# The split of an expert's weights begun three tiles ahead of its first tile

## The chip, the cores and the metric

The kernel runs on one core of one Trainium2 chip. The metric is device time in microseconds (us), the median of three runs. PE is TensorE, PEld its weight loads, DVE VectorE, ACT ScalarE, POOL GpSimd and SP SyncE. L1456 is line 1456 of the kernel before.

## The reference

One transformer layer on 2 x 1024 tokens of 512 channels, all in float32: a layer norm with adaptive scale and shift, linear attention with 16 heads, a gated residual, a second norm, and a mixture of experts with 32 routed experts (4 for each token) and a shared one. Only the routed part matters here:

```python
scores = jnp.sqrt(jax.nn.softplus(logits))
_, idx = jax.lax.top_k(scores + expert_bias, K)            # K = 4 of 32 experts
topv = jnp.take_along_axis(scores, idx, axis=1)
topv = topv / (topv.sum(axis=-1, keepdims=True) + 1e-20)
def body(acc, xs):                                         # for each of the 32 experts
    wg, wu, wd, p = xs
    return (acc + p[:, None] * _clamped_swiglu(flat, wg, wu, wd), None)
```

The inputs are fixed, so the number of tokens of each expert is fixed too. Counted in tiles of 128 rows, rounded up, experts 0 to 31 have 4 3 3 2 3 2 2 2 1 1 2 4 2 2 3 3 2 2 4 3 2 2 2 3 2 3 2 4 3 2 2 2 tiles, 79 in all, and the kernel runs 80 (an even number).

## The kernel before

Attention and routing come first, then the routed experts, in a loop over tiles of 128 (token, expert) pairs sorted by expert. Each tile gathers its 128 rows from DRAM (POOL, L479), transposes them (PE, L956), multiplies them by the gate and up weights of its expert (PE, L1003 to L1006), clips (DVE, L1495), applies silu (ACT, L724), gates (DVE, L1499), transposes the activations (PE, L1030), multiplies them by the down weights (PE, L1043 to L1047), scales the result (ACT, L720) and adds it into DRAM by an indirect scatter (POOL, L500).

PE multiplies float32 as three products of a rounded high part and a rest: high x high, high x rest and rest x high. So the weights of each expert, 3072 numbers on each of 128 partitions, must be split before its first tile. This split comes in two halves of 1536 numbers. For each half ACT writes the rounded copy into `hi_ring` (`split_hi`, L679), then DVE writes the rest in place into `w_big` (`split_lo`, L1456). PE waits ahead of each tile until both halves of its expert are done (`w_ready`, L1009). The weights lie in a ring of four slots; SP loads expert e into its slot once the last tile of expert e - 4 is through its products (`ring_step`, L361), and says so to ACT (`arrived`).

The order on each engine is written out by hand, and each engine works its list in order. One tile is one `step` on ACT (L729) and on DVE (L1506), and one `tile` on PE (L990). ACT's step t does: the high part of the activations of tile t - 1 (L713), the high part of the rows of tile t + 1 (L675), then the halves of weights that are due, then silu of tile t, then the scaled output of tile t - 1, which waits for an earlier scatter. DVE's step t does: the rest of the activations of tile t - 1 (L1503), the clip, the gating, the rest of the rows of tile t + 1 (L1449), two small copies that POOL's next gather waits for (L1443, L1445), then the halves that are due. POOL gathers for tile t + 2 and scatters tile t - 2 in turn.

Which halves are due is read from a small table, `etab[0, 1, t]`: the expert whose split begins at tile t, or 0. Its first half is done in step t and its second half in step t + 1. Where two experts begin in consecutive steps, one step holds two halves:

```python
for begun, part_ in ((before, 1), (e, 0)):
    if begun is not None:
        with ve.If(begun != 0):
            split_lo(begun, (begun & (RING - 1)) * EW, part_)
```

DVE builds the table while the shared expert runs (`tile_tables`, L1418). In it `ex` is the expert of each tile and `nxt` marks the first tile of each expert. Before the change the entry at the first tile of expert e is e + 2 (`AHEAD` is 2); experts 0 and 1 are split ahead of the loop.

Of the kernel before, what the change touches and what calls it, by code (L numbers as in the profile page):

```python
# [17 lines left out]
ALU = mybir.AluOpType  # L18
# [3 lines left out]
P = 128  # L22
# [10 lines left out]
NE, K, I = 32, 4, 256  # L33
# [6 lines left out]
MAXT = (TOK * K + NE * P) // P  # L40
# [14 lines left out]
def layer(nc, x, wq, wk, wv, wo, router, bias, gate, up, down, sgate, sup, sdown, c, wmod, out):  # L55
    with ExitStack() as ctx:
        place = {}

        def sb(name, shape, dt=F32):
            place[name] = nc.sbuf_base  # L60
            return ctx.enter_context(nc.sbuf_tensor(name, shape, dt))
# [46 lines left out]
        cnt = sb("cnt", [P, 4, NE])  # L108
# [5 lines left out]
        etab = sb("etab", [1, 2, TABW], I32)  # L114
        tend_i = sb("tend_i", [1, NE + 2], I32)

        ps = ctx.enter_context(nc.psum_tensor("ps", [P, 8, 512], F32))
# [56 lines left out]
        AHEAD = 2  # L174
# [5 lines left out]
        rt = w_flat[:, EW:EW + 6 * D].rearrange("p (a t e) -> p a t e", a=6, e=NE)  # L180
# [87 lines left out]
        for i in range(NT + 2):  # L268
            if 1 <= i <= NT:
                tnum["a", i - 1] = len(tnum)  # L270
            if i in R_AT and R_AT[i][1] < 2:
                g, n = R_AT[i]
# [807 lines left out]
        def _(ve):  # L1080
            count = [0]

            def link(*ins):

                for i in ins:
                    count[0] += 1
                    i.then_inc(dve_step, 1)
                ve.wait_ge(dve_step, count[0])
# [181 lines left out]
            for i in range(NT + 2):  # L1270
# [16 lines left out]
                if 1 <= i <= NT:  # L1287

                    t = i - 1
# [5 lines left out]
                if i >= 2:  # L1295
                    t = i - 2
                    n = number["wo", t]
# [120 lines left out]
            def tile_tables():  # L1418

                tables = rt[0:1, 1].rearrange("p t e -> p (t e)")  # L1420
                ex, needs, nxt = (tables[:, n * P:n * P + MAXT] for n in range(3))
                ve.wait_ge(ended_row, 1)
                link(ve.tensor_copy(needs, ps[0:1, 5, 0:MAXT]), ve.memset(etab[:, :, :], 0), ve.memset(nxt[:, 0:1], 1.0))
                link(ve.tensor_scalar(ex, needs, float(NE - 1), None, ALU.min))

                link(ve.tensor_tensor(nxt[:, 1:], ex[:, 1:], ex[:, 0:MAXT - 1], ALU.is_gt),
                     ve.tensor_scalar(needs, ex, float(AHEAD), None, ALU.add), ve.tensor_copy(tend_i[:, 0:NE], cnt[0:1, 1, :]),
                     ve.tensor_copy(etab[:, 0, 0:MAXT], ex))
                link(ve.tensor_tensor(nxt, nxt, needs, ALU.mult))
                link(ve.tensor_scalar(needs, nxt, float(NE), None, ALU.is_lt),  # L1430
                     ve.tensor_scalar(tend_i[:, NE:NE + 1], tend_i[:, NE - 1:NE], 1, None, ALU.add))
                link(ve.tensor_tensor(etab[:, 1, 0:MAXT], nxt, needs, ALU.mult),
                     ve.tensor_single_scalar(tend_i[:, NE:NE + 1], tend_i[:, NE:NE + 1], 1, ALU.arith_shift_right))
                link(ve.tensor_scalar(tend_i[:, NE:NE + 1], tend_i[:, NE:NE + 1], -2, None, ALU.add))
                ve.tensor_single_scalar(tend_i[:, NE + 1:NE + 2], tend_i[:, NE:NE + 1], 1, ALU.arith_shift_right).then_inc(tables_ready, 1)
                ve.sem_inc(route_over, 1)
# [21 lines left out]
            for kind, g in ORDER:  # L1458
                if kind == "in":

                    if g == NG - 1:
                        tile_tables()
                    shared_clip(g, 0)
                    shared_clip(g, 1)
                    shared_gate(g)
                if kind == "logits":
                    softplus(g)
                    choose(g)
                if kind == "prefix":
                    probs()  # L1470
                    places()
                if kind == "table":
                    slot_table()
                if kind == "first":
                    ve.wait_ge(tables_ready, 1)
                    take_p(0, 0, expert_of(0))
                    x_low(0, 0)
                    for n in range(len(SPLIT)):
                        split_lo(0, 0, n)
                if kind == "out" and g == NG - 1:  # L1480
                    shared_rows(g)
                    for e in range(1, AHEAD):
                        for n in range(len(SPLIT)):
                            split_lo(e, e * EW, n)
# [107 lines left out]
```

## Time and profile before

| | us |
|---|---|
| median of three runs | 885.17 |
| lowest, highest | 882.67, 885.79 |
| the profiled execution, whole time | 880.95 |
| its span | 879.2 |
| PE busy in the span | 760.9 (87%) |
| DVE, ACT, POOL busy | 556.9, 380.6, 325.5 |

The loop over tiles fills the second half of the span. "Busy" is the time in which an engine worked on an instruction; a wait is the idle time just before an instruction, put down to what ended last. The chain of waits followed back from the end is on PE for 58% of the span.

### The profile page before, as it was taken

The numbers are of one execution on the slowest core, as the hardware profiler recorded it, in microseconds if no ns is written. First come the engines' busy times: TensorE is split into PE (matmuls) and PEld (weight loads), VectorE is DVE, ScalarE is ACT, GpSimd is POOL, SyncE is SP. The second block draws the span as 40 slices with busy tenths as digits, with TensorE's granted clock in tenths as the row PEclk, the third lists the DMA queues.
The fourth block names the chain that finished last, engine by engine and source line by source line (L and its number), as shares of the span: only waits on it lengthen the run. The fifth ranks groups of instructions, "written<-read, shape, count | busy, mean of one in ns | idle before, by whom it ended". The sixth has DMA issues, their size and how long they took to land.

```text
span 879.2 us, 14884 instructions
## 1 busy us (share of the span) xinstructions
PE 760.9 (87%) x3592; PEld 576.8 (66%) x3594; DVE 556.9 (63%) x1156; ACT 380.6 (43%) x641; POOL 325.5 (37%) x235
## 2 busy tenths in 40 slices
PE   3799999989896689988899998999999999999800
PEld 1587888878764234355587876778888877877600
DVE  3755454257777833675866776767676776756448
ACT  3432232222243332110555765766675766655400
POOL 1000000003765300001176665567666666666400
PEclk9899999999999699999999998999999999999955
DMA  9707300050110501211279899788997989876588
GB/s 344 281 1 256 103 1 1 1 214 2 49 49 33 219 1 48 60 48 38 74 172 231 233 271 296 195 219 230 236 257 183 266 232 249 240 194 113 98 268 327
DMA packets 55199, 139.19 MB, mean 158 GB/s; under 512 B 7553, under 2 KB 7681, under 8 KB 54657
## 3 DMA queue, kind: packets, MB, share of 16 engines
q1 hardware_dynamic: 37088, 94.99, 30.3%
q0 software_dynamic: 18080, 43.82, 24.5%
q8 instruction: 16, 0.26, 0.1%
q14 instruction: 15, 0.11, 0.0%
HBM read 100.00 MB, written 38.80 MB: 158 GB/s over the span
## 4 chain that ended last, share of the span: by engine, by line
PE 58%; DMA 14%; DVE 13%; issue 6%; POOL 4%; ACT 3%; DVEq 1%; ACTq 0%; SPq 0%; POOLq 0%
DMA expert_sums<-scratch,stage_out 8%; PE ps L793 7%; PE ps L778 6%; PE ps L780 6%; PE ps L779 6%; PE ps L1003 5%; PE ps L1005 4%; PE ps L1006 4%; DMA work<-h_rows,stage_in 4%; PE ps L921 3%; PE ps L956 2%; PE ps L1047 2%; PE ps L1043 2%; PE ps L1044 2%; PE ps L805 2%
## 5 line engine op out<-in xcount | busy, mean ns | idle before, releaser
L500 POOL DMA_INDIRECT expert_sums<-scratch,stage_out x80 | 179.2, 2239 | 120.8 <-DVE stage_in L1445 56.0
L1005 PE MATMUL ps<-hi_ring,xgT_hi 128*128 x320 | 133.3, 417 | 4.2 <-DVE w_big L1456 4.2
L479 POOL DMA_INDIRECT work<-h_rows,stage_in x82 | 84.5, 1030 | 119.3 <-DVE stage_in L1415 72.2
L1006 PE MATMUL ps<-w_big,xgT_hi 128*128 x320 | 126.1, 394 | 0.0
L1456 DVE TENSOR_TENSOR w_big<-w_big,hi_ring (+1 forms) x64 | 111.6, 1748 | 0.0
L679 ACT ACTIVATE hi_ring<-w_big (+1 forms) x64 | 94.4, 1484 | 0.0
L437 POOL TENSOR_TENSOR xs<-xs,scratch 128x512 f32<-128x512 f32 x12 | 15.7, 1314 | 198.6 <-DVEq L1304 198.6
L1003 PE MATMUL ps<-hi_ring,xgT_lo 128*128 x320 | 87.1, 394 | 0.0
L1499 DVE TENSOR_TENSOR scratch<-scratch 128x256 f32<-128x256 f32 x80 | 34.1, 427 | 71.6 <-ACT scratch L724 70.1
L1495 DVE TENSOR_SCALAR scratch<-ps 128x512 f32<-128x512 f32 x80 | 55.2, 690 | 36.6 <-PE ps L1003 35.1
L1005 PEld LDWEIGHTS ps<-hi_ring,xgT_hi 128*128 128x128 f32 x320 | 60.8, 190 | 14.7 <-issue 5.4
L1003 PEld LDWEIGHTS ps<-hi_ring,xgT_lo 128*128 128x128 f32 x320 | 60.5, 189 | 14.3
L1006 PEld LDWEIGHTS ps<-w_big,xgT_hi 128*128 128x128 f32 x320 | 61.0, 191 | 9.6 <-issue 0.2
L1043 PE MATMUL ps<-hi_ring,actT_hi 128*128 x160 | 62.8, 393 | 0.8 <-ACT actT_hi L713 0.8
L1044 PE MATMUL ps<-w_big,actT_hi 128*128 x160 | 62.5, 390 | 0.0
L793 PE MATMUL ps<-w_qh 128*128 128x512 f32 x128 | 58.1, 614 | 0.0
L1142 DVE TENSOR_SCALAR scratch<-scratch 128x512 f32<-128x512 f32 x32 | 13.6, 426 | 69.3 <-ACT scratch L569 69.2
L1449 DVE TENSOR_TENSOR xgT_lo<-ps,xgT_hi 128x512 fp32r<-128x512 f32 x81 | 55.4, 683 | 0.0
L713 ACT ACTIVATE actT_hi<-ps 128x256 fp32r<-128x256 f32 x80 | 30.7, 384 | 56.3 <-PE ps L1030 55.5
L675 ACT ACTIVATE xgT_hi<-ps 128x512 fp32r<-128x512 f32 x81 | 48.6, 600 | 12.6 <-PE ps L956 9.8
L720 ACT ACTIVATE scratch<-ps,pcol 128x512 f32<-128x512 f32 x80 | 53.8, 672 | 0.0
L724 ACT ACTIVATE scratch<-scratch 128x256 f32<-128x256 f32 x80 | 33.4, 417 | 46.2 <-DVE scratch L1495 42.3
(222 smaller groups left out, 1508.1 us busy)
## 6 DMA issues: line engine op xcount, KB each, us to landing
w_big<-in_gate_dram SPq DMA_DIRECT2D x32, 512.0 KB, 4.4
w_big<-in_up_dram SPq DMA_DIRECT2D x32, 512.0 KB, 6.4
w_big<-in_down_dram SPq DMA_DIRECT2D x32, 512.0 KB, 5.6
expert_sums<-scratch SPq DMA_DIRECT2D x1, 4352.0 KB, 16.9
xs<-in_x_dram SPq DMA_DIRECT2D x4, 1024.0 KB, 10.3
h_rows<-work SPq DMA_DIRECT2D x4, 1024.0 KB, 4.2
expert_sums<-scratch SPq DMA_DIRECT2D x16, 256.0 KB, 2.0
w_qh<-expert_sums SPq DMA_DIRECT2D x8, 512.0 KB, 10.4
```

Of the source, the lines that this page charges most:

```text
L479: pool.indirect_dma_start(out=xg[:, slot, :], out_offset=None, in_=h2_dram, in_offset=bass.IndirectOffsetOnAxis(ap=stage_in[:, slot:slot + ...
L500: pool.indirect_dma_start(out=acc_dram[par], out_offset=bass.IndirectOffsetOnAxis(ap=stage_out[:, par:par + 1], axis=0), in_=ye[:, par, :] ...
L679: sc.activation(hi_ring[:, bass.ds(base + at, n)], w_big[:, bass.ds(base + at, n)], ACT.Copy)\
L793: mm = pe.matmul(out, *operands, start=first, stop=last)
L1003: mm = pe.matmul(ps[:, 2 + par, :], xgT_lo[:, par, cols], w_hi[:, :, kc, :], start=False, stop=(kc == C - 1))
L1005: pe.matmul(ps[:, 2 + par, :], xgT_hi[:, par, cols], w_hi[:, :, kc, :], start=(kc == 0), stop=False)
L1006: mm = pe.matmul(ps[:, 2 + par, :], xgT_hi[:, par, cols], w_lo[:, :, kc, :], start=False, stop=False)
L1043: pe.matmul(y, hi, d_hi[:, m, :], start=(m == 0), stop=False)
L1044: pe.matmul(y, hi, d_lo[:, m, :], start=False, stop=False)
L1449: ve.tensor_tensor(xgT_lo[:, par, :], ps[:, par, :], xgT_hi[:, par, :].bitcast(F32), ALU.subtract).then_inc(xgT_ready, 1)
L1456: ve.tensor_tensor(w.bitcast(F32R), w, hi_ring[:, bass.ds(base + at, n)].bitcast(F32), ALU.subtract).then_inc(w_ready, 1)
L1495: ve.tensor_scalar(guc[:, par, :], ps[:, 2 + par, :], -ALPHA, ALPHA, ALU.max, ALU.min).then_inc(guc_ready, 1)
```

## The change

Only `tile_tables` changes. The second row of the table is filled by two other rules. If tile t + 3 is the first tile of an expert e of 2 or above, and e is at most two experts after the expert of tile t, the split of e begins at tile t (`at3`). If tile t is the first tile of its expert and tile t + 2 belongs to an expert at least two further on, the split of that expert begins at tile t (`at2`). At most one of the two holds for a tile. No wait, transfer or instruction of the loop itself is edited.

```diff
@@ -1418,18 +1418,23 @@
             def tile_tables():
 
                 tables = rt[0:1, 1].rearrange("p t e -> p (t e)")
-                ex, needs, nxt = (tables[:, n * P:n * P + MAXT] for n in range(3))
+                ex, later, nxt = (tables[:, n * P:n * P + MAXT] for n in range(3))
+                more = rt[0:1, 3].rearrange("p t e -> p (t e)")
+                by3, by2, at3, at2 = (more[:, n * P:n * P + MAXT - 3] for n in range(4))
                 ve.wait_ge(ended_row, 1)
-                link(ve.tensor_copy(needs, ps[0:1, 5, 0:MAXT]), ve.memset(etab[:, :, :], 0), ve.memset(nxt[:, 0:1], 1.0))
-                link(ve.tensor_scalar(ex, needs, float(NE - 1), None, ALU.min))
+                link(ve.tensor_copy(later, ps[0:1, 5, 0:MAXT]), ve.memset(etab[:, :, :], 0), ve.memset(nxt[:, 0:1], 1.0))
+                link(ve.tensor_scalar(ex, later, float(NE - 1), None, ALU.min))
 
                 link(ve.tensor_tensor(nxt[:, 1:], ex[:, 1:], ex[:, 0:MAXT - 1], ALU.is_gt),
-                     ve.tensor_scalar(needs, ex, float(AHEAD), None, ALU.add), ve.tensor_copy(tend_i[:, 0:NE], cnt[0:1, 1, :]),
-                     ve.tensor_copy(etab[:, 0, 0:MAXT], ex))
-                link(ve.tensor_tensor(nxt, nxt, needs, ALU.mult))
-                link(ve.tensor_scalar(needs, nxt, float(NE), None, ALU.is_lt),
+                     ve.scalar_tensor_tensor(out=later, in0=ex, scalar=float(AHEAD), in1=ex, op0=ALU.is_ge, op1=ALU.mult),
+                     ve.tensor_tensor(by3, ex[:, 3:], ex[:, 0:MAXT - 3], ALU.subtract),
+                     ve.tensor_tensor(by2, ex[:, 2:MAXT - 1], ex[:, 0:MAXT - 3], ALU.subtract),
+                     ve.tensor_copy(tend_i[:, 0:NE], cnt[0:1, 1, :]), ve.tensor_copy(etab[:, 0, 0:MAXT], ex))
+                link(ve.scalar_tensor_tensor(out=at3, in0=by3, scalar=float(AHEAD), in1=nxt[:, 3:], op0=ALU.is_le, op1=ALU.mult),
+                     ve.scalar_tensor_tensor(out=at2, in0=by2, scalar=float(AHEAD), in1=nxt[:, 0:MAXT - 3], op0=ALU.is_ge, op1=ALU.mult))
+                link(ve.tensor_tensor(at3, at3, later[:, 3:], ALU.mult), ve.tensor_tensor(at2, at2, ex[:, 2:MAXT - 1], ALU.mult),
                      ve.tensor_scalar(tend_i[:, NE:NE + 1], tend_i[:, NE - 1:NE], 1, None, ALU.add))
-                link(ve.tensor_tensor(etab[:, 1, 0:MAXT], nxt, needs, ALU.mult),
+                link(ve.tensor_tensor(etab[:, 1, 0:MAXT - 3], at3, at2, ALU.add),
                      ve.tensor_single_scalar(tend_i[:, NE:NE + 1], tend_i[:, NE:NE + 1], 1, ALU.arith_shift_right))
                 link(ve.tensor_scalar(tend_i[:, NE:NE + 1], tend_i[:, NE:NE + 1], -2, None, ALU.add))
                 ve.tensor_single_scalar(tend_i[:, NE + 1:NE + 2], tend_i[:, NE:NE + 1], 1, ALU.arith_shift_right).then_inc(tables_ready, 1)
```

## Rows read from the trace of the kernel before

**Rows 1.** The page: span, PE busy, granted clock in 40 slices.

```profile
span 879.2 us, 14884 instructions
PE   3799999989896689988899998999999999999800
PEclk9899999999999699999999998999999999999955
```

**Rows 2.** Timeline (start us, length us): L1003, first and last of 80 tiles.

```profile
430.94 1.09 PE L1003 MATMUL ps<-hi_ring,xgT_lo 128*128 x4
...
828.45 1.09 PE L1003 MATMUL ps<-hi_ring,xgT_lo 128*128 x4
```

**Rows 3.** Windows of 40 us (busy PE to POOL, PEclk): worst; sum of nine.

```profile
540.00:580.00 40.00, 34.73 (x157) 27.49 (x155) 25.67 (x45) 22.80 (x40) 22.71 (x14) 0.91 0.80 217
...
sum 360.00, PE 348.37 PEld 283.38 DVE 248.95 ACT 230.79 POOL 233.59; mean PE 38.71 PEld 31.49 DVE 27.66 ACT 25.64 POOL 25.95
```

**Rows 4.** PE's waits, tile loop (line, released by: us, times, longest us).

```profile
PE ps L1005 <- DVE w_big L1456: 4.2, 1, 4.2
PE ps L956 <- DMA work<-h_rows,stage_in: 4.2, 6, 1.9
```

**Rows 5.** Timelines of ACT, DVE, PE around the first product of tile 23.

```profile
539.15 2.85 ACT L679 ACTIVATE hi_ring<-w_big  x2
...
543.39 3.42 DVE L1456 TENSOR_TENSOR w_big<-w_big,hi_ring  x2
...
545.58 0.79 PE L1005 MATMUL ps<-hi_ring,xgT_hi 128*128 x1 [4.21 <-DVE w_big L1456]
```

**Rows 6.** Timelines of DVE, PE: halves, and first products two tiles on.

```profile
533.01 1.75 DVE L1456 TENSOR_TENSOR w_big<-w_big,hi_ring  x1
...
535.87 0.39 PE L1005 MATMUL ps<-hi_ring,xgT_hi 128*128 x1
...
807.41 1.75 DVE L1456 TENSOR_TENSOR w_big<-w_big,hi_ring  x1
...
810.83 0.39 PE L1005 MATMUL ps<-hi_ring,xgT_hi 128*128 x1
```

**Rows 7.** Timelines of PE, DVE: pair of halves in step 23, and L1003.

```profile
538.92 1.09 PE L1003 MATMUL ps<-hi_ring,xgT_lo 128*128 x4
...
554.56 3.42 DVE L1456 TENSOR_TENSOR w_big<-w_big,hi_ring  x2
...
555.63 1.09 PE L1003 MATMUL ps<-hi_ring,xgT_lo 128*128 x4
...
557.89 0.42 DVE L1503 TENSOR_TENSOR actT_lo<-ps,actT_hi 128x256 fp32r<-128x256 f32 x1
...
558.37 0.73 PE L1047 MATMUL ps<-hi_ring,actT_lo 128*128 x2 [0.72 <-DVE actT_lo L1503]
...
561.51 1.07 PE L1003 MATMUL ps<-hi_ring,xgT_lo 128*128 x4
```

**Rows 8.** Groups by line (busy us, mean ns | idle us): scatters, ACT's halves.

```profile
L500 POOL DMA_INDIRECT expert_sums<-scratch,stage_out x79 | 177.6, 2248 | 118.4 <-DVE stage_in L1445 56.0 <-ACT scratch L720 50.8 <-issue 10.3
...
L679 ACT ACTIVATE hi_ring<-w_big x60 | 88.9, 1484 | 0.0
```

**Rows 9.** Timelines of POOL, DVE: a scatter ahead of a half, one behind.

```profile
532.93 1.59 POOL L500 DMA_INDIRECT expert_sums<-scratch,stage_out  x1 [1.60 <-ACT scratch L720]
...
537.60 1.75 DVE L1456 TENSOR_TENSOR w_big<-w_big,hi_ring  x1
...
537.85 2.96 POOL L500 DMA_INDIRECT expert_sums<-scratch,stage_out  x1 [2.04 <-ACT scratch L720]
```

**Rows 10.** Timeline of DVE: the tables and the clips behind them.

```profile
407.62 0.41 DVE L1430 TENSOR_SCALAR w_qh<-w_qh 1x96 f32<-1x96 f32 x1
...
409.17 0.69 DVE L1336 TENSOR_SCALAR scratch<-ps 128x512 f32<-128x512 f32 x1 [0.42 <-issue]
...
411.59 0.69 DVE L1340 TENSOR_SCALAR scratch<-ps 128x512 f32<-128x512 f32 x1 [1.73 <-PE ps L793]
```

## What was predicted

> **What bounds the kernel now.** I read the page first: TensorE (PE) is busy 87% of the span, and its clock row has one dip in the slices of the expert stage [rows 1]. Then I measured that stage tile by tile, from the start of each tile's last gate/up products (L1003): 80 tiles, first and last in [rows 2]. 828.45 - 430.94 = 397.51 us for 79 steps is 5.03 us a tile; the median step of those 80 rows is 4.79 us, and 79 x 4.79 = 378.4, so about 19 us of the stage is loss. The windows show the same: PE is busy 348.4 of 360 us, and the worst window holds a stretch at a lower clock [rows 3]. The list of PE's waits names the losses: one wait of 4.2 us for a split on VectorE (DVE), and six for gathers that together make 4.2 us [rows 4]; the others are under 1.2 us each. ScalarE (ACT), DVE and GpSimd (POOL) matter only where they delay PE.
>
> Only one of these waits is for what the change moves, and it is the longest. The tiles per expert, worked out from the reference's routing, are 4 3 3 2 3 2 2 2 1 1 2 4 2 2 3 3 and so on; the 60 split halves of experts 2 to 31 begin in the trace where this list says. Experts 8 and 9 have one tile each, so the split of expert 10, begun at tile 21, has only two tiles of lead. Its second half belongs to step 22. There ACT does two halves before its silu, DVE's second half of expert 10 follows only at 543.39, and PE begins expert 10 at 545.58, after 4.2 us idle [rows 5].
>
> **The change, part by part.** No instruction of a tile is added or taken: both kernels run the same 60 halves, 1.48 us each on ACT and 1.75 us on DVE. Only the step that holds them changes. Working the new table out: experts 9, 10 and 11 keep their steps 19, 21 and 22; the other 27 begin 1 to 4 tiles later, always three tiles ahead of their first tile. Terms:
>
> (a) *The 4.2 us wait.* Expert 10 can't be begun three tiles ahead: tile 20 belongs to expert 7, three experts back, so the second rule of the table puts it at tile 21, as before. Steps 21 and 22 hold the same halves in both kernels (first half of 10; second half of 10 and first of 11). The wait and the slow clock behind it stay: 0 us.
>
> (b) *Less lead for 27 experts.* The second half now runs in the step two tiles ahead of its first use. What is late next is that half, against the first product of that tile (L1005). I measured this distance for halves already in the trace: for each of the 55 DVE halves of experts 2 to 31 outside steps 21 to 23, the time from its end to the first L1005 two tiles on. The smallest is 535.87 - 533.01 - 1.75 = 1.11 us (step 20), the last 810.83 - 807.41 - 1.75 = 1.67 us [rows 6], the median 1.65 us. From the end of the late half in (a), 543.39 + 1.75 = 545.14, PE took 0.44 us to start [rows 5]. So 1.11 - 0.44 = 0.67 us is left in the worst of 55 places: 0 us. If that cover were gone, PE would stall by what is missing at up to 27 places; that is the first rival.
>
> (c) *A pair of halves in one step* moves. Now steps 22 and 23 hold two halves; then 19 and 22. In step 23 DVE's pair ran 3.42 us, the rest of the activations (L1503) came behind it, PE waited 0.72 us, and that tile took 561.51 - 555.63 = 5.88 us, 1.09 over the usual [rows 7]. This is saved: step 23 keeps one half, and steps 24 and 25 hold none. The pair in step 19 costs at least 0 and at most the longer queue on DVE, 3.42 - 1.75 = 1.67 us. It is the same pair ahead of the same L1503, so I take 1.09 for it: sum 0, bounds -1.1 and +0.6 us.
>
> (d) *Landed weights.* Beginning later could only save a wait for the loads, and ACT has none: the split group on ACT shows 0.0 us idle ahead of it [rows 8]. The loads themselves are issued by SP on PE's progress (gu_done, y_done), which the change doesn't touch: 0 us.
>
> (e) *POOL's queue.* A scatter issue (L500) took 1.59 us ahead of a half and 2.96 us where it began 0.25 us after one: it ended 1.46 us after the half's end, 539.35 [rows 9]. So a DVE half holds a scatter up until it ends, and the gathers queue behind the scatters on POOL. The mean issue is 2.248 us [rows 8]: (2.248 - 1.59) x 79 = 52 us of holding up, of which PE feels the 4.2 us of gather waits. Twelve steps gain halves and twelve lose them, 58 steps hold some in both kernels. Equal numbers: 0 us. Bounds: every newly covered step makes one gather wait of the mean length, 12 x 0.7 = +8.4 us; or the six waits go, -4.2 us. The Trainium skill (SBUF — State Buffer, "Who interferes with whom") says a DVE operation with two SBUF inputs contends only with GpSimd's reads, and infers that descriptor generation, which writes, isn't held up. The trace speaks against that here; by the page this term would be 0 with no bounds, and the sum the same.
>
> (f) *The tables* (tile_tables) have 19 instructions on DVE where there were 15, in as many linked groups. The rows about them lie up to 0.41 us (L1430), so the four cost 0 to 4 x 0.41 = 1.6 us. DVE does them ahead of the clip L1336 at 409.17, whose bank PE needs again only when the next product ends, about 411.5, where L1340 waits for PE [rows 10]: 411.5 - 409.17 - 0.69 = 1.6 us of cover. 0 us; without cover 1.6.
>
> **Sum**: 0 us, bounds -1.1 - 4.2 = -5.3 and +0.6 + 8.4 + 1.6 = +10.6 us. The profiled execution took 880.95 us (span 879.2); the median of the three runs is 885.17, 4.2 above it, and the runs spread over 3.1 us. I forecast against the median: 885.2.
>
> **Rivals.**
> 1. *Late halves, slower.* Three tiles of lead are too few in practice: DVE falls behind wherever ACT waits for a scatter, and each of the 27 moved experts begins with a stall. It decides from a delay of 0.67 us (worst place) to 1.65 - 0.44 = 1.2 us (usual place) on DVE. If DVE is late by one more half, 1.67 us, each expert loses about 0.46 us: 27 x 0.46 = +12 us, 898. For it: the one case with less lead stalls, and the distances are thin, 1.1 to 1.7 us where they were a tile more. Against: the 55 places lie all along the stage, beside fast and slow scatters, and none is short.
> 2. *POOL's phase, slower or faster.* The newly covered steps are those whose gathers are late, 885.2 + 8.4 = 894; or the freed ones were, 885.2 - 4.2 = 881. For it: the 52 us of (e) are the largest stock that the change reshuffles. Against: equal numbers of steps, and of the 52 us all but 4.2 are not felt.
> 3. *The long wait goes, faster.* If step 22 reached the halves of expert 10 earlier, the tile at 23 would lose its 4.2 us and the two behind it their slow clock; from 538.92 to 561.51 three tiles took 22.6 us [rows 7] against 3 x 4.79 = 14.4, so 8 us at most: 877. Against: the table leaves those two steps as they are.
> 4. *The change does nothing:* that is nearly the forecast, as the moved halves run on engines with time to spare.
>
> **How the numbers follow.** Forecast (within 881 to 889.6) 0.80; rival 1 0.09; rival 2 slower 0.04, faster 0.03; rival 3 0.04. About 0.5%, 4.4 us, is what a measurement of this kernel can tell from no change. Faster by more: 0.03 + 0.04 = 0.07; slower by more: 0.09 + 0.04 = 0.13; within: 0.80. The range goes from 881.0 (the gather waits gone) to 890.0 (half the bound of (e) and a few tenths of each other term).
>
> **What would show it.** The wait of L1005 for L1456 should stand once, 4 us long, at tile 23 again. A second row of that kind, or a count above one, is rival 1. L1047's 0.7 us wait should sit at tile 20 and not at tile 25. The total of gather waits should stay within a few us of 4.2; a total near 12 or near 0 is rival 2. DVE's clip L1336 should start up to 1.6 us later against the tables, with PE's products beside it unbroken. I am wrong if the stage from the first to the last L1003 row differs from 397.5 us by more than 4.4.

## The result, and the profile of the changed kernel

| | before | changed |
|---|---|---|
| median, 20 runs each (us) | 885.62 | 881.33 |
| lowest, highest | 880.28, 893.21 | 878.64, 885.32 |
| ratio, 95% interval | | 0.9957 [0.9936, 0.9978] |
| the profiled execution, its span | 880.95, 879.2 | 880.83, 879.1 |

The forecast was no change. The changed kernel is faster by about 0.4%, which is just under the 0.5% that the forecast called "within", but the interval leaves 1 out. A second comparison (after_again, below) gave 0.9978 [0.9960, 0.9997]. The two profiled executions took the same time, so the gain can't be read off this pair. It lies in the spread: before reaches 893, the changed kernel 885, while the lowest times are 1.6 us apart.

The page of the changed kernel has nearly the lines of [rows 1], with the one dip of the clock:

```profile
span 879.1 us, 14889 instructions
...
PE   3799999989896699988899997999999999999800
...
PEclk9899999999999599989999999999999999999955
```

The timeline of PE, first and last L1003 (start us, length us), which answers to [rows 2]:

```profile
432.31 1.09 PE L1003 MATMUL ps<-hi_ring,xgT_lo 128*128 x4
...
828.27 1.09 PE L1003 MATMUL ps<-hi_ring,xgT_lo 128*128 x4
```

The loop took 828.27 - 432.31 = 395.96 us, 1.55 less than before, and began 1.37 us later. PE's waits in the loop (line, released by: us, times, longest us), for [rows 4]:

```profile
PE ps L1005 <- DVE w_big L1461: 4.2, 1, 4.2
PE ps L956 <- DMA work<-h_rows,stage_in: 4.2, 5, 1.1
...
PE ps L1047 <- DVE actT_lo L1508: 0.5, 1, 0.5
```

The gather waits sum to 4.2 us in both, so what the forecast named as the sign of rival 2, a total near 12 or near 0, isn't there. The long wait stands, once, as forecast; DVE's split is now L1461. Around tile 23 the timelines of DVE and PE, for [rows 5] and the tiles behind it for [rows 7]:

```profile
546.93 3.42 DVE L1461 TENSOR_TENSOR w_big<-w_big,hi_ring  x2
...
549.11 0.65 PE L1005 MATMUL ps<-hi_ring,xgT_hi 128*128 x1 [4.23 <-DVE w_big L1461]
...
553.31 1.09 PE L1003 MATMUL ps<-hi_ring,xgT_lo 128*128 x4
...
558.10 1.09 PE L1003 MATMUL ps<-hi_ring,xgT_lo 128*128 x4
...
562.88 1.09 PE L1003 MATMUL ps<-hi_ring,xgT_lo 128*128 x4
```

Tiles 24 and 25 now take 4.79 and 4.78 us, where tile 25 took 5.88. Here a tile's time runs from the L1003 row of the tile before it to its own. The pair of halves moved to step 19 does at tiles 20 and 21 what it did at tile 25 (timelines of DVE and PE):

```profile
530.71 3.42 DVE L1461 TENSOR_TENSOR w_big<-w_big,hi_ring  x2
...
532.05 1.09 PE L1003 MATMUL ps<-hi_ring,xgT_lo 128*128 x4
...
534.05 0.41 DVE L1508 TENSOR_TENSOR actT_lo<-ps,actT_hi 128x256 fp32r<-128x256 f32 x1
534.52 0.73 PE L1047 MATMUL ps<-hi_ring,actT_lo 128*128 x2 [0.46 <-DVE actT_lo L1508]
```

Outside step 22, the least distance of a second half, end of half to first product two tiles on, is 669.49 - 666.49 - 1.75 = 1.25 us (timelines of DVE and PE, for [rows 6]); the middle one of all the second halves is 1.7 us:

```profile
666.49 1.75 DVE L1461 TENSOR_TENSOR w_big<-w_big,hi_ring  x1
...
669.49 0.39 PE L1005 MATMUL ps<-hi_ring,xgT_hi 128*128 x1
```

The tables are still covered (timeline of DVE, for [rows 10]): L1340 waits for PE for 1.47 us, where it waited 1.73.

```profile
410.80 0.69 DVE L1336 TENSOR_SCALAR scratch<-ps 128x512 f32<-128x512 f32 x1
...
412.96 0.69 DVE L1340 TENSOR_SCALAR scratch<-ps 128x512 f32<-128x512 f32 x1 [1.47 <-PE ps L793]
```

The scatters are held up by halves as much as before: the mean issue of all 80 is 2.240 us (the page's group, for [rows 8]), where the 79 of [rows 8] have 2.248 and all 80 of that trace 2.239:

```profile
L500 POOL DMA_INDIRECT expert_sums<-scratch,stage_out x80 | 179.2, 2240 | 119.7 <-DVE stage_in L1450 54.8
```

### The profile page after: what moved, and what is told of

The parts are those of the page before. It is cut to its first block, busy times and chain, and to the rows that moved or that the text cites. A ratio compares the mean times of both kernels' runs of the same rounds, so it can differ in the third digit from the quotient of the medians.

```text
span 879.1 us, 14889 instructions
## 1 busy us (share of the span) xinstructions
PE 762.0 (87%) x3593; PEld 578.2 (66%) x3594; DVE 557.4 (63%) x1160; ACT 380.7 (43%) x641; POOL 325.1 (37%) x235
## 4 chain that ended last, share of the span: by engine, by line
PE 63%; DVE 12%; DMA 11%; issue 5%; POOL 3%; ACT 3%; DVEq 1%; ACTq 0%; SPq 0%; POOLq 0%
PE ps L793 7%; PE ps L778 6%; PE ps L780 6%; PE ps L779 6%; PE ps L1003 6%; PE ps L1005 5%; PE ps L1006 5%; DMA expert_sums<-scratch,stage_out 4%; DMA work<-h_rows,stage_in 4%; PE ps L956 3%; PE ps L1047 3%; PE ps L1043 3%; PE ps L1044 3%; PE ps L921 3%; PE ps L805 2%
## 5 line engine op out<-in xcount | busy, mean ns | idle before, releaser
L1461 DVE TENSOR_TENSOR w_big<-w_big,hi_ring (+1 forms) x64 | 111.6, 1748 | 0.0
L1003 PE MATMUL ps<-hi_ring,xgT_lo 128*128 x320 | 86.7, 393 | 0.0
L1003 PEld LDWEIGHTS ps<-hi_ring,xgT_lo 128*128 128x128 f32 x320 | 60.0, 188 | 14.0
L956 PE MATMUL ps<-ident,work 128*128 128x128 f32 x324 | 49.4, 275 | 4.2 <-DMA work<-h_rows,stage_in 4.2
```

The lines of the kernel that those rows point to most:

```text
L956: mm = pe.transpose(ps[:, par, m * P:(m + 1) * P], xg[:, slot, m * P:(m + 1) * P], ident[:, :])
L1003: mm = pe.matmul(ps[:, 2 + par, :], xgT_lo[:, par, cols], w_hi[:, :, kc, :], start=False, stop=(kc == C - 1))
L1461: ve.tensor_tensor(w.bitcast(F32R), w, hi_ring[:, bass.ds(base + at, n)].bitcast(F32), ALU.subtract).then_inc(w_ready, 1)
```

## The experiments

Theory A: the change relieves single places, the tiles behind the long wait above all, or a wait for weights that land late. Theory B: it changes which scatters and gathers are late under the load traffic (rival 2). Each run is set beside runs of the kernel before on the same chip; the chips differ between groups.

**More executions of before, and the new starts for a part of the experts.** b1 and b2 are the kernel before, one execution each. v_ge12 and v_lt12 build both tables and choose by the number of the expert (the bounds are 12 to 31, or 2 to 11):

```diff
+                link(ve.tensor_scalar(keep, ins_t, float(NEW_LO), None, ALU.is_ge))
+                link(ve.tensor_tensor(nxt, ins_t, keep, ALU.mult))
...
+                link(ve.tensor_tensor(etab[:, 1, 0:MAXT], nxt, keep, ALU.add))
```

> The kernel before, unchanged, to read another of its executions: its 20 runs spread from 880.3 to 893.2 us, the changed kernel's only from 878.6 to 885.3. Theory A (the weights of experts 12 and 13, whose split begins two steps after their load, land late in some executions, and ACT waits with silu queued behind): if this execution takes 886 us or more, ACT's splits (L679) or the tiles 23 to 27 hold the excess of 4 to 8 us. Theory B (phase of POOL's scatters and gathers): the excess is spread over several gather waits of 1 to 2 us anywhere in the loop. If it takes under 883 us, both expect the trace that is already there.

> The kernel before once more, with the same expectations: at 886 us or more, theory A puts the excess into ACT's splits and tiles 23 to 27, theory B into gather waits spread over the loop.

> The new start for experts 12 to 31 alone, experts 2 to 11 begun as before. Theory A: the whole gain, ratio about 0.996, as experts 12 and 13 are the ones with the least lead after their load. Theory B: about two thirds of the gain by the number of moved experts (20 of 27), ratio about 0.997. If the gain comes from the steps ahead of tile 21, ratio 1.000.

> The new start for experts 2 to 11 alone, experts 12 to 31 begun as before. Theory A: no gain, ratio 1.000, and a spread of times like that of the kernel before. Theory B: a third of the gain or less, ratio 0.999. If the gain comes from the steps ahead of tile 21, ratio 0.996.

b1 took 883.51 us and b2 879.84; in neither did ACT wait ahead of a split, and neither was long enough to tell the theories apart. PE's waits for gathers, first b1, then b2:

```profile
PE ps L956 <- DMA work<-h_rows,stage_in: 3.3, 5, 1.6
```

```profile
PE ps L956 <- DMA work<-h_rows,stage_in: 2.7, 4, 0.9
```

v_ge12 has a ratio of 1.0005 [0.9975, 1.0034], v_lt12 one of 1.0036 [1.0008, 1.0063]. By the two theories v_ge12 should have had 0.996 or 0.997 and v_lt12 1.000 or 0.999. Neither came out, and of the third case, a gain ahead of tile 21, only the 1.000 of v_ge12 did. Both carry eleven more linked groups on DVE, and their loops began at 437.04 and 435.04 us against 430.94 to 433.19 in the three traces of before: by these traces the control itself cost 2 to 6 us. What stands is their difference, as both pay for it: the late experts' new starts are better than the early experts' by 0.3%.

**The starts alone, with the table written by constants.** The second row of the table is written once, at the start of the kernel, and the table code is cut to its first row. So all kernels of this kind pay the same:

```diff
+            STARTS = {2: 0, 3: 4, 4: 7, ...}    # expert: tile, c_old; c_new has 2: 4, 3: 7, 4: 9, ...
+            link(ve.memset(etab[:, 1, :], 0))
+            link(*[ve.memset(etab[:, 1, t:t + 1], e) for e, t in STARTS.items()])
```

> The split table's row written by constants at the start of the kernel, with the values of the kernel before, so that the tables cost the same in all four kernels of this group; row 0 is computed as before. Both theories: some 1 to 2 us below the kernel before, as fewer table instructions stand ahead of the last shared products; about 884 us, spread over 8 to 10 us. It is the reference of this group.

> The same with the values of the changed kernel. If the change of starts alone makes the gain: 3 to 5 us below c_old, about 880, and a narrower spread. If the gain came from the way the tables are computed: equal to c_old.

> c_old once more, beside the three kernels of this group on the same chip. Every theory: 884 to 885 us in the mean, spread over 8 us or more; it is the reference of this group.

> c_new once more (new starts as constants). c_old gave 884.9 and 884.3 us in the mean of two groups, c_new 882.7 in one. If the starts alone make the gain: 882 to 883.5 again. If c_new was low by luck: 884.

| | median | lowest, highest | ratio to before |
|---|---|---|---|
| c_old | 884.68 | 880.67, 892.22 | 1.0006 [0.9977, 1.0035] |
| c_old_again | 884.42 | 879.97, 890.61 | 1.0007 [0.9983, 1.0031] |
| c_new | 882.84 | 880.29, 885.68 | 0.9980 [0.9963, 0.9997] |
| c_new_again | 881.49 | 879.41, 887.17 | 0.9986 [0.9957, 1.0015] |

The 24 runs with the old starts have a mean of 884.6 us, the 24 with the new ones 882.5. The difference is 2.1 us, with a standard error of 0.8 from their spreads of 3.3 and 2.0 us. Against the mean of the kernel before on the same chip, c_old and c_old_again are 0.7 us longer and the two c_new 1.5 and 1.6 shorter, so the chips don't make the difference. So the starts make the gain, and not the way the tables are computed. It is smaller than the first comparison showed, and than the 3 to 5 us expected of c_new. The 1 to 2 us that the shorter table code was to save in c_old did not show. And the gain sits at the top: over 886 us took 7 of the 24 old ones and 1 of the 24 new ones.

The profiled executions of c_old (888.91 us) and c_old_again (886.48) are such long ones. Not all of their length comes from the loop: against the trace of before (880.95) their loops began 2.7 and 2.4 us later and took 5.5 and 3.3 us longer. PE's waits in c_old (columns as above), and then two windows of it (us, length, busy of PE to POOL, PEclk, DMA share, GB/s):

```profile
PE ps L956 <- DMA work<-h_rows,stage_in: 7.6, 7, 2.6
PE ps L1005 <- DVE w_big L1454: 4.2, 1, 4.2
```

```profile
715.00:720.00 5.00, 3.35 (x13) 2.78 (x14) 1.56 (x3) 3.17 (x6) 2.57 (x2) 0.80 0.63 175
720.00:725.00 5.00, 5.00 (x24) 4.07 (x23) 3.15 (x6) 2.74 (x6) 0.11 (x1) 0.86 0.90 271
```

The gathers cost PE 7.6 us here and 7.9 in c_old_again, against 4.2, 3.3 and 2.7 in the three traces of before; in the traces of the changed kernel, after_again and the two c_new they cost 4.2, 3.5, 5.2 and 4.9. These four executions took 880.8 to 883.8 us, the three of before 879.8 to 883.5, and among executions of like length the new starts show no shorter gather waits. So no trace shows that the new starts avoid the long ones. That the waits go with the length of the loop is seen: over the 16 traces with full loads that keep the wait of 4.2 us for the split, the correlation is 0.8, from 2.0 us of gather waits and a loop of 395.4 us (c_12_13) to 7.6 and 403.0 (c_old).

The longest one in c_old is followed by a stretch at less than the full granted clock, 0.80 and 0.86 in the windows that hold its end and what comes behind it; tiles 55 and 56 lost 4.4 us to a wait of 2.57. What ran ahead of it is seen in the timelines of DVE, SP, POOL and PE of c_old:

```profile
704.37 1.75 DVE L1454 TENSOR_TENSOR w_big<-w_big,hi_ring  x1
...
705.35 2.24 POOL L500 DMA_INDIRECT expert_sums<-scratch,stage_out  x1 [1.95 <-ACT scratch L720]
...
706.51 0.33 SPq L328 DMA_DIRECT2D w_big<-in_gate_dram  x1
706.95 0.45 SPq L329 DMA_DIRECT2D w_big<-in_up_dram  x1
...
707.89 1.23 POOL L479 DMA_INDIRECT work<-h_rows,stage_in  x1 [0.30 <-issue]
...
716.65 0.66 PE L956 MATMUL ps<-ident,work 128*128 128x128 f32 x4 [2.57 <-DMA work<-h_rows,stage_in]
```

DVE's half ends at 704.37 + 1.75 = 706.12, and the scatter's issue, begun during it, ends 1.47 us later, at 705.35 + 2.24 = 707.59; the gather's issue follows at 707.89, one microsecond behind the loads of the next expert, and PE gets its rows 716.65 - 707.89 = 8.8 us later. But the half isn't shown to be the cause here: with the 1.59 us of a free scatter the issue would have ended at 706.94, 0.65 us earlier and still behind the first load. And the gather of this same tile was late with later starts too: in c_ge12 (below, new starts from expert 12 on) it is the longest of PE's gather waits:

```profile
PE ps L956 <- DMA work<-h_rows,stage_in: 7.2, 7, 2.3
```

**Which experts.**

> Constant table, old values but for experts 12 and 13, begun at tiles 26 and 28 in place of 23 and 25. Theory A (relief of the steps behind the long wait): the whole gain, within 1 us of c_new; the tiles 24 and 25 lose their 1.5 to 2 us of excess. Theory B (phase along the loop): within 1 us of c_old.

> Constant table, old values up to expert 13, new ones for experts 14 to 31. Theory A: within 1 us of c_old. Theory B: most of the gain, 2 to 4 us below c_old, with the small losses at the loop's turns (tiles that are multiples of four, and the next ones) smaller.

> Constant table, new starts for experts 12 to 31, old ones for 2 to 11. If the gain comes from the later experts and the pair of halves moved to step 19 takes about 1 us of it back: 3 to 3.5 us below c_old_again, 1 us below c_new, with a narrow spread. If the gain is spread over all moved experts: 1.5 to 2 us below c_old_again.

> Constant table, new starts for experts 2 to 11, old ones for 12 to 31. If the gain comes from the later experts: 0 to 1.5 us above c_old_again, with its wide spread, and 1.9 us of excess at tiles 20 and 21. If the gain is spread over all moved experts: 0.5 to 1 us below.

| new starts for | median | mean less that of its c_old | ratio to before |
|---|---|---|---|
| 12, 13 (c_12_13) | 883.78 | -0.8 (-1.6 without its one run of 892.95) | 1.0001 [0.9982, 1.0020] |
| 14 to 31 (c_ge14) | 883.42 | -1.2 | 0.9993 [0.9977, 1.0008] |
| 12 to 31 (c_ge12) | 883.49 | -1.3 | 0.9987 [0.9964, 1.0010] |
| 2 to 11 (c_lt12) | 886.82 | +2.6 | 1.0035 [1.0007, 1.0064] |

Moving experts 12 and 13 alone took the excess from tiles 24 and 25, as Theory A said (in its trace they take 4.76 and 4.77 us). Whether it brings the whole gain, as Theory A's strong form has it, can't be told: the ratio is 1.0001 where c_new has 0.9980, but the intervals overlap. The mean of c_ge14 lies between what the two theories expected, that of c_ge12 nearer to the smaller of its two forecasts, and c_lt12 is above both of its own. The early experts' new starts alone are a loss, as in v_lt12, and more than the 1 us of the moved pair. The parts don't add up: -1.3 and +2.6 would make a loss, but both together are 2.1 us faster. The errors are about 1 us each, so this is a hint and no proof that the parts work on each other. It stays open.

**Little load traffic.** s_old and s_new are c_old and c_new with a quarter of each load of experts 4 to 31; the other three quarters are left out (the gate load of the edit is shown, up and down are alike):

```diff
+                part_loaded = not (isinstance(e, int) and e < RING)
+                if part_loaded:
+                    sp.dma_start(g[:, 0:1, :], gate[bass.ds(e, 1)].rearrange("e p c i -> p (e c) i")[:, 0:1, :]).then_inc(in_landed[s], 16)
...
+                    return
```

> c_old with the weights of experts 4 to 31 loaded only to a quarter (the rest of a slot keeps what an earlier expert left), so that the transfers of gathers and scatters meet little other traffic. Theory A (fixed stalls of single tiles): s_old minus s_new is the same 2 to 3 us as with full loads. Theory B (late gathers under load traffic, whose sum differs from run to run): the gather waits go, the spread falls to under 1 us, and only the fixed part of about 1 us is left between the two.

> c_new with the weights of experts 4 to 31 loaded only to a quarter. Theory A: 2 to 3 us below s_old. Theory B: about 1 us below s_old, both with a narrow spread.

s_old has a median of 878.96 us (877.09 to 879.36, 6 runs) and s_new 880.45 (876.70 to 882.67, 8 runs). PE's waits, first s_old, then s_new, list no gather at all:

```profile
PE ps L1013 <- DVE w_big L1462: 4.2, 1, 4.2
PE ps L1038 <- issue: 3.2, 9, 0.5
...
PE ps L1055 <- DVE actT_lo L1509: 1.1, 1, 1.1
```

```profile
PE ps L1013 <- DVE w_big L1462: 4.2, 1, 4.2
PE ps L1038 <- issue: 4.0, 11, 0.5
...
PE ps L1055 <- DVE actT_lo L1509: 0.9, 1, 0.9
```

Without late gathers the new starts gain nothing; in the means they lose 1.4 us (880.0 against 878.6, standard error 0.7). Theory A expected the same 2 to 3 us here and falls. The gain needs the load traffic, as Theory B says: against the means with full loads the old starts become 6.0 us shorter and the new ones 2.4. The median gather landed 4.6 us after its issue in s_old and 4.5 in s_new, against 5.2 to 6.0 in the four traces of the constant kernels with full loads. But two of Theory B's forecasts missed. The fixed gain of about 1 us was wrong in sign. And the spread did not fall to under 1 us: it is 2.3 us in s_old and 6.0 in s_new. The profiled execution of s_new is its longest, 882.67 us, without any gather wait; its loop began 2.2 us later than that of s_old and took 2.4 us longer. So late gathers are not the only source of spread.

**The size of the first comparison.**

> The changed kernel once more. The first comparison gave a ratio of 0.9957, the pair with constant tables 0.9975 (882.73 against 884.92 us in the mean). If the size of the first was partly luck of the sample: 0.997 to 0.998 here; if not, 0.996.

after_again: 881.43 us, ratio 0.9978 [0.9960, 0.9997], as expected if the size of the first comparison was partly luck of the sample. The 32 runs of the changed kernel have a mean of 881.7 us and no time over 886; the 45 runs of before beside them 884.7, and 13 over 886.

**Taking the long wait away.** The profile names one wait of 4.2 us that the change leaves. c_no_pair begins experts 3 to 11 at tiles 6, 8, 10, 12, 14, 16, 18, 20, 22, so that expert 10 too has three tiles of lead:

```diff
-            STARTS = {2: 4, 3: 7, 4: 9, 5: 12, 6: 14, 7: 16, 8: 18, 9: 19, 10: 21, 11: 22, ...}
+            STARTS = {2: 4, 3: 6, 4: 8, 5: 10, 6: 12, 7: 14, 8: 16, 9: 18, 10: 20, 11: 22, ...}
```

> Constant table as in c_new from expert 12 on, but experts 3 to 9 begun one to four tiles earlier, and expert 10 at tile 20, so that every expert has at least three tiles of lead and no step holds two halves. Every theory: the wait of 4.2 us ahead of tile 23 and the slow clock behind it go, and with them the 1.9 us of tiles 20 and 21: 7 us below c_new, about 875 to 876 us. If the weights of expert 10 land too late for step 20, ACT waits there and part of the loss stays.

It took 881.94 us, 0.9982 [0.9959, 1.0005], no better than c_new and 6 us above the forecast, though the wait for the split was gone. ACT's timeline and ACT's waits in c_no_pair show where it went:

```profile
503.30 1.49 ACT L679 ACTIVATE hi_ring<-w_big  x1 [2.12 <-SPq L359]
```

```profile
ACT hi_ring L679 <- SPq L359: 6.3, 3, 2.2
...
ACT hi_ring L679 <- SPq L357: 2.5, 2, 2.0
```

ACT waited five times, 8.8 us, for SP's word that weights had landed, with silu queued behind the split; tiles 15 to 17 and 19 to 21 took 5.8 to 6.0 us each. SP gives the word for expert e only after it has issued the load of expert e + 1. n_no_pair gives the first half of the word earlier, and n_new has this order of SP with the starts of c_new:

```diff
                 if noted is not None:
-                    note_arrival(noted, (s - 1) % RING)
+                    note_down(noted, (s - 1) % RING)
                 sp.wait_ge(y_done, done)
                 load_down(e, s)
+                note_in(i, s)
```

> c_no_pair, with SP telling ACT that an expert's gate and up weights have landed right after it has issued the down weights of the same expert, not after the load of the next expert. In c_no_pair ACT waited 8.8 us in all for SP's word ahead of splits. If those waits were the late word and not late weights: they go, tiles 15 to 21 lose about 1 us each, and the time falls to about 875 us, below both kernels. If the weights themselves were late: ACT still waits, and the time stays near 882.

> c_new with SP's earlier word on landed gate and up weights, starts unchanged. If n_no_pair is fast because the long wait ahead of tile 23 is gone and the word only makes that possible: equal to c_new, 882 to 883.5. If the earlier word alone gains: below 880.

n_no_pair: 877.17 us (874.53 to 881.07), 0.9924 [0.9897, 0.9951], the best of all. ACT's waits hold no wait for SP any more, and PE's none for a split:

```profile
PE ps L963 <- DMA work<-h_rows,stage_in: 6.8, 8, 1.5
PE ps L1037 <- issue: 2.7, 7, 0.5
PE ps L1037 <- DVE scratch L1504: 2.2, 2, 1.2
...
PE ps L1050 <- ACT actT_hi L720: 0.8, 1, 0.8
```

n_new: 882.06 us, 0.9988 [0.9959, 1.0016], as c_new. So the earlier word alone is worth nothing, the starts alone are worth nothing, and together they are worth 4 to 5 us against c_new (4.3 with each mean set against before on its own chip, 4.8 without). That is less than the 7 us expected; gather waits of 6.8 us remain, where the two traces of c_new have 5.2 and 4.9.

## Why the forecast was wrong, point by point

(a) *The long wait stays:* held. 4.23 us at tile 23, where it was 4.21. That there is time to win here is shown by n_no_pair, which takes away this wait and the pair of halves in step 19.

(b) *Less lead:* held. No new wait for a split, least distance 1.25 us outside step 22. Rival 1, the slower one, did not happen.

(c) *The pair of halves, sum 0, bounds -1.1 and +0.6:* the mechanism was right, the size off, within the bounds. I summed each tile's time over 4.78 us in five traces with the old starts (before, b1, b2, c_old, c_old_again) and four with the new ones (the changed kernel, after_again, c_new, c_new_again). Tiles 20 and 21 went from 0.9 to 1.9 us, tiles 22 to 25 from 8.4 to 6.5. That is +1.0 and -1.9, so -0.9 us; tile 25 alone saved 1.4 us, where the prediction took 1.09. With little load traffic, one trace each, the same sums give +1.2 and -0.5, a loss.

(d) *Landed weights, 0 us:* held. ACT never waits ahead of a split in the long executions of c_old, c_old_again and c_lt12 (890.09 us) either. But c_no_pair shows that this stall is close: there, with earlier splits, ACT waited 8.8 us for SP's word.

(e) *POOL's queue, 0 us, as equal numbers of steps gain and lose halves:* this is the step that failed. The holding up itself was as forecast, 2.240 us a scatter against 2.239. What failed is the next step, from equal holding up to equal cost for PE, and with it the chance of 0.03 for the faster side of rival 2. The runs show a gain of 2.1 us (standard error 0.8) with full loads and a loss of 1.4 (0.7) with a quarter of them. So the gain needs the load traffic, and the late gathers are the one entry that the light loads took from PE's list of waits in the loop. About 0.9 us of the gain lies in the tiles of (c); an estimate of what is left for this step is -1 to -2 us, from a whole gain of 2.1 us in the constant kernels and 3.0 in all runs of the changed kernel against before. That is inside the bound of -4.2 that the prediction gave, but the six waits did not go, as rival 2 had it. I also took the term from one trace of before, 880.95 us, at the low end of a spread of 13 us, where those of c_old and c_old_again have nearly twice its gather waits. That the gain is cut from the top of the spread is shown by the times. That long gather waits fill a part of the top is shown in these two long traces; another part, 2.4 to 2.7 us, lies ahead of the loop. That the new starts meet fewer long gather waits is argued, not shown, and why they should stays open.

(f) *The tables, 0 us:* held. Their cover shrank by 0.26 us. v_ge12 and v_lt12, with eleven more groups, show what happens past it.

The time itself, 881.33, lies just inside the range, whose low edge of 881.0 stood for gather waits that are gone. They are not, so that is luck. The change's ratio is the better measure, since the median of before moved with more runs from 885.17 to 885.62 and, in other comparisons, to between 883.1 and 885.1.

## What to carry to other kernels

When the times of a kernel spread over more than the effect you look for, one trace tells what a typical step does and not what the long executions do; ask which wait could be long in some of them, and read the trace of one. Equal counts of delays are no reason for a sum of zero where a queue carries a delay on into other traffic: run the pair with little of that traffic to see what it is worth. And when a split or a load is begun earlier, look at the word that releases it as well as at the data: here it came later than the data, and with both moved the long wait went.

## What was not expected

A DVE half holds up POOL's issue of a scatter to its end, in the changed kernel too, as its timelines of DVE and POOL show:

```profile
525.54 1.75 DVE L1461 TENSOR_TENSOR w_big<-w_big,hi_ring  x1
525.64 3.11 POOL L500 DMA_INDIRECT expert_sums<-scratch,stage_out  x1 [2.06 <-ACT scratch L720]
```

The issue ends 525.64 + 3.11 - 525.54 - 1.75 = 1.46 us after the half, as in [rows 9], and took 1.59 us where it began ahead of one [rows 9]. In the trace of before, 52 scatters began during a half, and each ended 1.46 to 1.52 us after it; the other 28 took 1.55 to 1.60 us.

And a control can cost more than what it measures: the two kernels that chose between tables in the loop's own code began their loops 2 to 6 us later than before.
